# The small half of a rank-160 gate: one full-width pass on four copied weight blocks, or eight matmuls on packed 32-row tiles

## The chip, the cores and the metric

The kernel runs on one core of one Trainium2 chip. The metric is the device time in microseconds (us) of one execution. A core has five engines that run side by side: PE (TensorE, matmuls), DVE (VectorE), ACT (ScalarE), POOL (GpSimd) and SP (SyncE, which here only starts DMAs). Every wait between them is a semaphore.

## The reference, cut to what matters

One layer: `x + attention(layernorm(x)) + experts(layernorm(x))` on 4 sequences of 1024 tokens with 256 channels. The attention is an RWKV-6 block (a recurrence with four heads of 64 and a gate); the experts are eight two-layer networks of which each token uses one.

```
w_in, k_in, v_in, r_in, g_in = five mixtures of x and the token before
g  = tanh(g_in @ Wg1) @ Wg2          # Wg1: 256 x 160, Wg2: 160 x 256
y  = wkv6(r, k, v, w, u)             # the recurrence
yn = (y - mean) / sqrt(var + eps) * gamma + beta      # per head
attention = (yn * g) @ Wo.T
experts   = relu(tokens @ W1[e] + b1[e]) @ W2[e] + b2[e], times the routing probability
```

The gate `g` has rank 160, that is 128 + 32. The change is about how the last 32 of the rank are computed.

## The kernel before, in words

Everything is fp32. The sequences are cut into 8 chunks (c) of 128 tokens, and the four sequences go in two pairs (u), so there are 16 units (u, c), and a unit holds 2 x 128 = 256 tokens (`UN`). The order of work is written out by hand for each engine: a head that normalises the input and computes the codes of the mixtures, a first stage (units (0,0) and (1,0), and the routing of tokens to experts), a loop of 14 halves, and a tail. `half(h)` ends unit (u, c), does the levels of the recurrence of the next unit, prepares unit (u, c+1), and puts two or three tiles of the experts (`tokens`, `hidden`, `down`) in between; halves 1, 7, 10 and 13 hold two tiles, half 0 none, the others three. `LAST` names the four tiles of the tail.

The gate of a unit: `gate_down` multiplies the mixture with `Wg1` into one bank of PSUM (G), 512 columns: 256 for the first 128 of the rank and 256 for the rest. The program's input `Wg1` has been padded to 256 columns, in which the last 32 of the rank stand four times. ACT takes the tanh of all 512 columns into `tg` (L1225) and makes a copy of the second half rounded to float32r (L1229, into the spare columns `tgh` of `con`). DVE's `gate_terms` (L1006) builds from both the tensor `tgx`: the rounded value in two of the four blocks of 32 partitions, and the value less its rounded one in the other two. `wg2x` holds in its four blocks the rounded and the remaining part of the last 32 rows of `Wg2` (made once by DVE in `centred`, L761 and L764). So `gate_up` is, for each of the two sequences, one fp32 matmul for the first 128 (L523) and one float32r matmul over 128 partitions for all products of the parts (L526), both into the bank `BB`. DVE's `gated` (L1000) multiplies `BB` with the normalised output into `z`, PE's `gated_back` (L533) transposes it, ACT copies it (L1272), `output` (L540) multiplies with `Wo`.

In the profile a fp32 matmul leaves two records of PE (x8 for four matmuls), a float32r matmul one.

The normalisation per head goes through POOL: DVE `variance` (L978, L980), POOL `deviation` (L1439, a power), DVE `normed` (L987) and `affine`, then DVE's next `level`. POOL also starts, in its written order, the gathers of expert rows (`tokens`, L1447) and the scatters to the output (`expert_rows`, L1461, and `attention_rows`, L1467); a scatter first waits until the one before it has landed (`after_last_sum`). `level` on PE (L452) and on DVE (L927, L943 to L945) alternate: a level of PE waits for DVE's last row of the level before.

Line 899 (`added`) gives the finished mixture, L357 is a mixture's matmul, L381 and L368 are small matmuls of the decay, L508 the state, L563 and L571 the two layers of the experts.

Of the kernel before, what the change touches and what calls it, by code (L numbers as in the profile page):

```python
# [6 lines left out]
F32 = mybir.dt.float32  # L7
# [26 lines left out]
UN = UB * P  # L34
NU = 2 * NCH
# [12 lines left out]
LOW = SPARE + 1  # L48
NCONST = LOW + 1
# [39 lines left out]
def program(nc, io):  # L89
    with ExitStack() as ctx:  # L90
        def sb(name, shape, dt=F32):
# [10 lines left out]

        wg1 = sb("wg1", [P, CC, 2 * P])
        wg2x = sb("wg2x", [P, C], F32R)
        wg2 = sb("wg2", [P, C])
# [26 lines left out]

        tg = sb("tg", [P, 2, 2 * UN])
        tgx = sb("tgx", [P, 2, UN], F32R)
# [44 lines left out]
            "ba mm m x tA tw tB d km k vm v rm r gm tg th tx gx "  # L179
# [25 lines left out]

        tgh = con[:, TRI:TRI + UN]

# [79 lines left out]
        def tensor_program(pe):  # L287
# [344 lines left out]
            pe.wait_ge(s["w"], 208)  # L632
# [70 lines left out]
        def vector_program(dve):  # L703
# [49 lines left out]
            def centred():  # L753
                mwv = small[:, 48:56]
                wv3 = wv[:, :, :].rearrange("p c (h i) -> p (c h) i", i=HEAD)
                dve.wait_ge(s["w"], 208)
# [3 lines left out]
                raw = sq[:, 0, :]  # L760
                dve.tensor_copy(wg2x[:, :], raw).then_inc(s["gx"])  # L761
                dve.wait_ge(s["gx"], 1)
                at = slice(2 * LORA, 4 * LORA)
                dve.tensor_tensor(wg2x[at, :], raw[at, :], wg2x[at, :].bitcast(F32), ALU.subtract).then_inc(s["gx"])  # L764
# [237 lines left out]
            def gate_terms(u, c):  # L1002

                dve.wait_ge(s["th"], seq(u, c) + 1)
                rest = tg[:, u, UN:2 * UN]
# [671 lines left out]
```

## Time and profile before

| | |
|---|---|
| median of 3 runs | 638.35 us (634.83, 638.35, 644.37) |
| profiled execution | 644.37 us, span from first to last instruction 642.7 us |
| mean granted clock of TensorE | 0.950 of full speed |
| PE busy | 571.5 us, 89% of the span |
| PE weight loads busy | 500.1 us, 78% |
| DVE busy | 454.3 us, 71% |
| ACT busy | 290.0 us, 45% |
| POOL busy | 192.7 us, 30% |

The profiled execution lies 6.0 us over the median, 1.7 us of its time are outside its span. Busy shares are means over stages: in the first 90 us the DMA engines are busy for 91% of the time, between 90 and 150 us PE is busy for 46.1 of 60 us and DVE for 46.7, and between 250 and 350 us PE for 98.1 of 100 us and DVE for 73.1.

### The profile page before, as it was taken

What the parts mean: (1) busy time and instruction counts of PE and PEld (TensorE: products, weight loads), DVE (VectorE), ACT (ScalarE), POOL (GpSimd) and SP (SyncE); (2) the same over time, 40 slices, a digit from 0 to 9 for tenths busy, and PEclk for the clock granted to TensorE, in tenths of its full rate; (3) what the DMA queues carried; (4) which work ended last, traced back from release to release, by engine and by line L of the source; (5) the groups of instructions that cost most, each with busy time, mean ns of one, the idle gap of its engine ahead of it and who ended that gap; (6) DMA issues with size and microseconds to landing.
All of it is one profiled execution on the core that took longest, in us unless ns stands there. A gap on an engine that the chain in (4) does not pass through costs nothing.

```text
span 642.7 us, 18524 instructions
## 1 busy us (share of the span) xinstructions
PE 571.5 (89%) x7250; PEld 500.1 (78%) x7250; DVE 454.3 (71%) x1112; ACT 290.0 (45%) x612; POOL 192.7 (30%) x147
## 2 busy tenths in 40 slices
PE   2799365987899999999999999999899999889984
PEld 1689254876789898989888879888688989778873
DVE  6785578678776868685858686867686868777532
ACT  3576110132355554545463446373536463444451
POOL 4120012003133424252423324343323333322423
PEclk9889585897999999999999999999999999899999
DMA  8988780697132423434232414242423434121332
GB/s 284 266 247 225 188 268 1 201 321 127 25 69 44 90 43 75 60 61 75 40 78 43 83 27 91 43 91 43 68 41 69 66 67 68 26 41 29 51 51 33
DMA packets 60711, 61.36 MB, mean 95 GB/s; under 512 B 5089, under 2 KB 55010, under 8 KB 60482
## 3 DMA queue, kind: packets, MB, share of 16 engines
q1 hardware_dynamic: 47810, 45.37, 27.0%
q0 software_dynamic: 11840, 14.42, 15.4%
q8 instruction: 59, 0.97, 0.6%
q10 hardware_dynamic: 976, 0.38, 0.2%
q14 instruction: 26, 0.21, 0.1%
HBM read 41.42 MB, written 23.07 MB: 100 GB/s over the span
## 4 chain that ended last, share of the span: by engine, by line
PE 68%; DVE 17%; issue 7%; DMA 2%; POOL 2%; SPq 2%; ACT 1%; DVEq 0%; ACTq 0%; POOLq 0%
PE F L571 10%; PE LL L452 8%; PE F L563 7%; PE G L388 6%; PE YB L540 4%; PE G L420 4%; PE YB L497 4%; PE G L357 4%; PE G L404 3%; DVE mix L891 3%; PE YB L495 3%; PE YB L318 2%; DVE K L944 2%; DMA AT<-in_rout 2%; PE YB L533 2%
## 5 line engine op out<-in xcount | busy, mean ns | idle before, releaser
L1461 POOL DMA_INDIRECT out<-ys,dst_row x39 | 65.5, 1679 | 200.3 <-DVE ys L1013 190.5
L891 DVE SCALAR_TENSOR_TENSOR mix<-G,vec,ba 128x256 f32<-128x256 f32 x160 | 69.6, 477 | 12.3 <-PE G L357 12.2
L571 PE MATMUL F<-w,hsT 128*128 x312 | 76.3, 387 | 1.6 <-ACT hsT L1312 1.6
L563 PE MATMUL F<-xsT,w1s 128*128 128x128 f32 x624 | 76.7, 276 | 0.7 <-ACT xsT L1294 0.7
L943 DVE TENSOR_TENSOR R<-R,D 128x256 f32<-128x256 f32 x112 | 51.9, 463 | 35.2 <-issue 26.9
L563 PEld LDWEIGHTS F<-xsT,w1s 128*128 128x128 f32 x624 | 73.9, 192 | 1.9 <-ACT xsT L1294 0.9
L927 DVE COPY_PREDICATED AP_<-msk,LL 128x256 f32<-128x256 uint32 x96 | 51.2, 534 | 29.2 <-PE LL L452 27.1
L1312 ACT ACTIVATE hsT<-F,b1c 128x128 f32<-128x128 f32 x156 | 44.5, 368 | 54.8 <-PE F L563 54.8
L452 PEld LDWEIGHTS LL<-R,K 64*64 64x64 f32 x2560 | 47.4, 140 | 27.2 <-issue 24.1
L452 PE MATMUL LL<-R,K 64*64 64x32 f32 x2560 | 55.7, 226 | 11.9 <-DVE D L945 11.8
L571 PEld LDWEIGHTS F<-w,hsT 128*128 128x128 f32 x312 | 57.1, 190 | 10.3 <-issue 2.0
L899 DVE TENSOR_TENSOR mix<-mix,xnT 128x512 f32<-128x512 f32 x80 | 55.3, 691 | 2.2
L1447 POOL DMA_INDIRECT xs<-xn_d,src_row x39 | 43.6, 1118 | 30.8 <-PE F L552 16.8
L357 PE MATMUL G<-cd,bst 128*128 128x256 f32 x160 | 41.8, 351 | 10.6 <-issue 6.5
L1013 DVE SCALAR_TENSOR_TENSOR ys<-F,of_row,b2t 128x256 f32<-128x256 f32 x39 | 18.8, 482 | 42.6 <-PE F L571 42.0
L944 DVE TENSOR_TENSOR K<-K,D 128x256 f32<-128x256 f32 x112 | 48.8, 436 | 0.0
L1294 ACT ACTIVATE xsT<-F 128x256 f32<-128x256 f32 x39 | 14.9, 383 | 74.8 <-PE F L552 73.5
L1439 POOL TENSOR_TENSOR gn<-gn,small 128x8 f32<-128x8 f32 x16 | 26.7, 1671 | 64.6 <-DVE gn L980 64.6
L1305 ACT ACTIVATE w1s<-w 128x1024 f32 x39 | 41.6, 1068 | 3.3 <-issue 3.2
L357 PEld LDWEIGHTS G<-cd,bst 128*128 128x128 f32 x160 | 26.3, 199 | 16.0 <-issue 6.6
L388 PE MATMUL G<-mix,wk 128*128 128x256 f32 x128 | 34.1, 413 | 3.2 <-ACT D L1202 3.2
L1435 POOL TENSOR_TENSOR ba<-xnT 128x512 f32<-128x512 f32 x16 | 17.4, 1088 | 63.4 <-DVE mix L891 63.1
(153 smaller groups left out, 1131.0 us busy)
## 6 DMA issues: line engine op xcount, KB each, us to landing
cd<-cd_d SPq DMA_DIRECT2D x32, 320.0 KB, 6.3
w<-in_W SPq DMA_DIRECT2D x16, 512.0 KB, 8.5
cd_d<-cd SPq DMA_DIRECT2D x32, 160.0 KB, 3.0
b2t<-in_b SPq DMA_DIRECT2D x39, 128.0 KB
w<-in_x SPq DMA_DIRECT2D x8, 512.0 KB, 9.4
xn_d<-w SPq DMA_DIRECT2D x8, 512.0 KB
out<-in_x SPq DMA_DIRECT2D x8, 512.0 KB, 8.8
out<-res POOLq DMA_DIRECT2D x16, 256.0 KB, 4.6
```

The lines of the kernel that those rows point to most:

```text
L357: i1 = pe.matmul(bk[:, cc * UN:(cc + 1) * UN], bst[:, n, cc * P:(cc + 1) * P], cd[:, u, n, :].bitcast(F32R), start=True, stop=True)
L388: i1 = pe.matmul(bank(u, c, name)[:, co * UN:(co + 1) * UN], w[:, cc, co * P:(co + 1) * P], mixed_in(u, c, n, cc), start=(cc == 0), stop=( ...
L452: i1 = pe.matmul(pairs[at, (h * CC + cc) * UB + b, 0:LEAF // 2], K[rows, u, cc, b, at], now, start=True, stop=True, tile_position=(HEAD * ...
L563: i1 = pe.matmul(FB[:, k * P:(k + 1) * P], w1s[:, cc, k, :], xsT[:, cc, :], start=(cc == 0), stop=(cc == 1))
L571: i1 = pe.matmul(FB[:, 0:C], hsT[:, k, :], w2[:, bass.ds(number[f] * (HC * C) + k * C, C)], start=(k == 0), stop=(k == HC - 1))
L891: i1 = dve.scalar_tensor_tensor(mixed_in(u, c, n, cc), bk[:, cc * UN:(cc + 1) * UN], cvec(LAM + CC * n, cc), ba[:, cc, :, :].rearrange("p ...
L899: dve.tensor_tensor(buf, buf, xunit(u, c, 1), ALU.add).then_inc(s["x"])
L927: dve.copy_predicated(to, m, now.rearrange("p g (n t) -> p g n t", t=B)).then_inc(s["a"])
L943: dve.tensor_tensor(r2, r2, bcast(tt[:, :, 0], B), ALU.mult)
L944: dve.tensor_tensor(k2, k2, bcast(tt[:, :, 1], B), ALU.mult)
L1312: i1 = act.activation(hsT[:, k, :], FB[:, k * P:(k + 1) * P], ACT.Relu, bias=b1c[:, bass.ds(number[f] * HC + k, 1)])
L1461: pool.indirect_dma_start(io["out"], bass.IndirectOffsetOnAxis(dst_row[:, f:f + 1], 0), ys[:, f % 2, :], None, compute_op=ALU.add).then_in ...
```

## The change

Nothing is copied four times or split in parts any more. `Wg1` and `Wg2` come in their own size. The last 32 of the rank are computed on tiles of the PE array. In `gate_down` the 128 tokens of a sequence are cut in four quarters of `QT` = 32; a quarter's matmul has 32 output partitions (a column tile), so that tokens' quarter g lies on partitions 32g to 32g+31 of 64 columns. In `gate_up` the matmul of a quarter contracts over these 32 partitions with a copy of the 32 rows of `Wg2` on the same partitions, and writes the partitions 32g to 32g+31 of `BB` (a tile of 32 rows and 32 columns on the diagonal of the array). ACT's tanh covers 256 + 64 columns. ACT's second copy, DVE's `gate_terms`, `wg2x`, and the semaphores th, tx and gx are gone. `Wg2`'s last rows come by four DMAs of 32 rows in place of one of 128; 16 in place of 13 loads count towards the semaphore w. And in POOL's tail `deviation(0, c)` stands two steps later.

```diff
@@ gate_down (PE)
-                for k in range(2):
-                    for cc in range(CC):
-                        i1 = pe.matmul(bk[:, k * UN:(k + 1) * UN], wg1[:, cc, k * P:(k + 1) * P], mixed_in(u, c, 4, cc), start=(cc == 0), stop=(cc == 1))
+                for cc in range(CC):
+                    pe.matmul(bk[:, 0:UN], wg1[:, cc, 0:P], mixed_in(u, c, 4, cc), start=(cc == 0), stop=(cc == 1))
+
+                for cc in range(CC):
+                    for g in range(4):
+                        i1 = pe.matmul(bk[LORA * g:LORA * (g + 1), UN:UN + UB * QT], wg1[:, cc, P:GR], mixture(u, c, 4)[:, cc, :, QT * g:QT * (g + 1)],
+                                       start=(cc == 0), stop=(cc == 1), tile_position=(0, LORA * g))
@@ gate_up (PE)
-                pe.wait_ge(s["tx"], q + 1)
-                if not q:
-                    pe.wait_ge(s["gx"], 2)
+                pe.wait_ge(s["tg"], q + 1)
...
                 for b in range(UB):
-                    pe.matmul(BB[:, b * C:(b + 1) * C], tg[:, u, b * P:(b + 1) * P], wg2[:, :], start=(b == 0), stop=False)
-
+                    pe.matmul(BB[:, b * C:(b + 1) * C], tg[:, u, b * P:(b + 1) * P], wg2[:, 0, :], start=(b == 0), stop=False)
                 for b in range(UB):
-                    i1 = pe.matmul(BB[:, b * C:(b + 1) * C], tgx[:, u, b * P:(b + 1) * P], wg2x[:, :], start=False, stop=(b == UB - 1))
+                    for g in range(4):
+                        at = slice(QT * g, QT * (g + 1))
+                        i1 = pe.matmul(BB[at, b * C:(b + 1) * C], tg[at, u, UN + QT * b:UN + QT * (b + 1)], wg2[at, 1, :],
+                                       start=False, stop=(b == UB - 1), tile_position=(QT * g, QT * g))
@@ centred (DVE)
-                raw = sq[:, 0, :]
-                dve.tensor_copy(wg2x[:, :], raw).then_inc(s["gx"])
...
-                dve.tensor_tensor(wg2x[at, :], raw[at, :], wg2x[at, :].bitcast(F32), ALU.subtract).then_inc(s["gx"])
@@ gate_terms (DVE), called once for each unit
-                dve.wait_ge(s["th"], seq(u, c) + 1)
-                rest = tg[:, u, UN:2 * UN]
-                dve.scalar_tensor_tensor(tgx[:, u, :], tgh, con[:, LOW:LOW + 1], rest, ALU.mult, ALU.add).then_inc(s["tx"])
@@ gate_down (ACT)
-                act.activation(tg[:, u, :], bank(u, c, "tg")[:, :], ACT.Tanh).then_inc(s["tg"])
-                act.wait_ge(s["tg"], q + 1)
-                if q:
-                    act.wait_ge(s["tx"], q)
-                act.activation(tgh.bitcast(F32R), tg[:, u, UN:2 * UN], ACT.Copy).then_inc(s["th"])
+                act.activation(tg[:, u, :], bank(u, c, "tg")[:, 0:UN + UB * QT], ACT.Tanh).then_inc(s["tg"])
@@ the tail (POOL)
             attention_rows(1, c - 1)
-            deviation(0, c)
             expert_rows(LAST[0])
             tokens(LAST[3])
+            deviation(0, c)
             expert_rows(LAST[1])
@@ loads (SP)
-                    (wg2[:, :], io["Wg2"][0:P, :]), (sq[:, 0, :], io["Wg2"][P:2 * P, :]),
+                    (wg2[:, 0, :], io["Wg2"][0:P, :]), *((wg2[LORA * g:LORA * (g + 1), 1, :], io["Wg2"][P:GR, :]) for g in range(4)),
@@ the host's arrays
-        "Wg1": four(g["a_Wg1"], 1), "Wg2": four(g["a_Wg2"], 0), "Wr": g["f_Wr"], "br": g["f_br"].reshape(E),
+        "Wg1": g["a_Wg1"], "Wg2": g["a_Wg2"], "Wr": g["f_Wr"], "br": g["f_br"].reshape(E),
```

What stands in a row on PE around `gate_up` and `gate_down`, in half 0 (each fp32 matmul counts once here; the shape is that of the output). Before:

```order
L523 MATMUL YB<-wg,tg 128x256 x2
L526 MATMUL YB<-wg2x,tgx 128x256 x2
L452 MATMUL LL<-R,K 64x32 x16
L533 MATMUL YB<-con,z 128x128 x4
L420 MATMUL G<-mix,wg 128x256 x4
L465 MATMUL LL<-R,K 64x64 x8
```

And of the change, where the lines have other numbers (L521 and L525 are `gate_up`, L414 and L418 `gate_down`):

```order
L521 MATMUL YB<-wg,tg 128x256 x2
L525 MATMUL YB<-wg,tg 32x256 x8
L451 MATMUL LL<-R,K 64x32 x16
L533 MATMUL YB<-con,z 128x128 x4
L414 MATMUL G<-mix,wg 128x256 x2
L418 MATMUL G<-mix,wg 32x64 x8
L464 MATMUL LL<-R,K 64x64 x8
```

Two matmuls have become eight small ones in each place, and they stand between groups that use the array whole or in tiles of 64.

The other place is POOL's queue in the tail, from `attention_rows(1, c - 1)` (out<-res) to `expert_rows(LAST[1])`. Before:

```order
L1467 DMA out<-res 128x2x256
L1439 TENSOR_TENSOR gn<-gn,small 128x8
L1461 DMA out<-ys,dst_row 4224x256
L1447 DMA xs<-xn_d,src_row 128x256
L1461 DMA out<-ys,dst_row 4224x256
```

And of the change:

```order
L1449 DMA out<-res 128x2x256
L1443 DMA out<-ys,dst_row 4224x256
L1429 DMA xs<-xn_d,src_row 128x256
L1421 TENSOR_TENSOR gn<-gn,small 128x8
L1443 DMA out<-ys,dst_row 4224x256
```

The power now stands behind one scatter and one gather.

## Rows read from the trace of the kernel before

**Rows 1.** The page, part 4: the chain that ended last, by engine

```profile
PE 68%; DVE 17%; issue 7%; DMA 2%; POOL 2%; SPq 2%; ACT 1%; DVEq 0%; ACTq 0%; POOLq 0%
```

**Rows 2.** Groups of instructions: busy us, mean ns | idle before

```profile
L523 PE MATMUL YB<-wg,tg 128*128 128x256 f32 x64 | 18.9, 420 | 0.0
...
L1229 ACT ACTIVATE con<-tg 128x256 fp32r<-128x256 f32 x16 | 6.7, 416 | 0.5
...
L1006 DVE SCALAR_TENSOR_TENSOR tgx<-con,tg 128x256 fp32r<-128x256 f32 x16 | 7.6, 477 | 0.0
```

**Rows 3.** Timeline of PE, 317 to 326: start us, us, what [idle before]

```profile
317.72 1.13 PE L523 MATMUL YB<-wg,tg 128*128 128x256 f32 x4
...
318.93 1.95 PE L563 MATMUL F<-xsT,w1s 128*128 128x128 f32 x16
322.03 0.67 PE L452 MATMUL LL<-R,K 64*64 64x32 f32 x32 [1.16 <-DVE D L945]
323.14 0.66 PE L533 MATMUL YB<-con,z 128*128 128x128 f32 x4 [0.44 <-DVE z L1000]
323.63 1.89 PE L420 MATMUL G<-mix,wg 128*128 128x256 f32 x8
325.45 0.68 PE L465 MATMUL LL<-R,K 64*64 64x64 f32 x16
326.06 1.99 PE L540 MATMUL YB<-wo,sq 128*128 128x256 f32 x8
```

**Rows 4.** Timeline of PE: matmuls on tiles, and what follows them

```profile
39.06 2.39 PE L318 MATMUL YB<-D,tg 128*32 128x128 f32 x80
41.38 1.95 PE L305 MATMUL LL<-w1s,xnT 128*128 128x8 f32 x16
...
333.19 0.64 PE L508 MATMUL YB<-V,yn 128*64 128x64 f32 x16
333.75 0.50 PE L357 MATMUL G<-cd,bst 128*128 128x256 f32 x2
```

**Rows 5.** Timeline of PE, 355 to 367, no idle time named

```profile
355.65 0.67 PE L452 MATMUL LL<-R,K 64*64 64x32 f32 x32
356.42 0.65 PE L533 MATMUL YB<-con,z 128*128 128x128 f32 x4
...
365.64 0.64 PE L508 MATMUL YB<-V,yn 128*64 128x64 f32 x16
366.34 0.50 PE L357 MATMUL G<-cd,bst 128*128 128x256 f32 x2
```

**Rows 6.** Timeline of DVE in the same half as rows 3

```profile
320.14 1.74 DVE L945 TENSOR_TENSOR D<-D 128x16 f32<-128x16 f32 x1
```

**Rows 7.** Timelines of DVE and PE in half 0

```profile
134.16 0.48 DVE L1006 SCALAR_TENSOR_TENSOR tgx<-con,tg 128x256 fp32r<-128x256 f32 x1
...
154.15 2.07 PE L523 MATMUL YB<-wg,tg 128*128 128x256 f32 x4
```

**Rows 8.** Timeline of DVE in the head, the end of the weights' preparation

```profile
39.44 0.29 DVE L761 CAST wg2x<-sq 128x256 fp32r<-128x256 f32 x1
39.76 0.42 DVE L764 TENSOR_TENSOR wg2x<-sq,wg2x 64x256 fp32r<-64x256 f32 x1
```

**Rows 9.** Timelines in the tail: POOL, then DVE, then PE

```profile
606.68 1.67 POOL L1439 TENSOR_TENSOR gn<-gn,small 128x8 f32<-128x8 f32 x1 [1.69 <-DVE gn L980]
609.04 1.66 POOL L1461 DMA_INDIRECT out<-ys,dst_row  x1 [0.69 <-issue]
611.00 1.04 POOL L1447 DMA_INDIRECT xs<-xn_d,src_row  x1 [0.30 <-issue]
...
608.63 0.69 DVE L987 TENSOR_TENSOR yn<-YB,gn 128x512 f32<-128x512 f32 x1
...
612.04 0.67 PE L452 MATMUL LL<-R,K 64*64 64x32 f32 x32 [0.32 <-DVE D L945]
613.14 1.99 PE L571 MATMUL F<-w,hsT 128*128 x8 [0.43 <-ACT hsT L1312]
```

More of the change, by code:

```diff
@@ L34 @@
 UN = UB * P
+QT = P // 4
 NU = 2 * NCH
@@ L47 @@
 SPARE = 3 * P
-LOW = SPARE + 1
-NCONST = LOW + 1
+NCONST = SPARE + 1
 RANK8 = 0
@@ L101, in program @@
         wk, wr, wv, wo = (sb(n, [P, CC, C]) for n in ("wk", "wr", "wv", "wo"))
-        wg1 = sb("wg1", [P, CC, 2 * P])
-        wg2x = sb("wg2x", [P, C], F32R)
-        wg2 = sb("wg2", [P, C])
+        wg1 = sb("wg1", [P, CC, GR])
+        wg2 = sb("wg2", [P, 2, C])
         vec = sb("vec", [P, NVEC])
@@ L131, in program @@
         V = sb("V", [P, 2, UB, C])
-        tg = sb("tg", [P, 2, 2 * UN])
-        tgx = sb("tgx", [P, 2, UN], F32R)
+        tg = sb("tg", [P, 2, UN + UB * QT])
         tw = sb("tw", [UB * TDR, P])
@@ L177, in program @@
             "cr0 cr1 "
-            "ba mm m x tA tw tB d km k vm v rm r gm tg th tx gx "
+            "ba mm m x tA tw tB d km k vm v rm r gm tg "
             "ru lev a gr big spread "
@@ L204, in program @@
         ident = con[:, IDN:IDN + P]
-        tgh = con[:, TRI:TRI + UN]
         aT = AT[:, 0].rearrange("p h c b n -> p (h c b n)")
@@ L630, in tensor_program @@
                     ln_logits(j - 1)
-            pe.wait_ge(s["w"], 208)
+            pe.wait_ge(s["w"], 256)
             mixed(0, 0, 0)
@@ L755, in centred @@
                 wv3 = wv[:, :, :].rearrange("p c (h i) -> p (c h) i", i=HEAD)
-                dve.wait_ge(s["w"], 208)
+                dve.wait_ge(s["w"], 256)
                 dve.tensor_reduce(mwv, wv3, AX.X, ALU.add).then_inc(s["step"])
@@ L759, in centred @@
                 dve.tensor_scalar(mwv, mwv, 1.0 / HEAD, None, ALU.mult).then_inc(s["step"])
-                raw = sq[:, 0, :]
-                dve.tensor_copy(wg2x[:, :], raw).then_inc(s["gx"])
-                dve.wait_ge(s["gx"], 1)
-                at = slice(2 * LORA, 4 * LORA)
-                dve.tensor_tensor(wg2x[at, :], raw[at, :], wg2x[at, :].bitcast(F32), ALU.subtract).then_inc(s["gx"])
                 dve.wait_ge(s["step"], 3)
@@ L1000, in gated @@
                 dve.tensor_tensor(flat(z), flat(yn), BB[:, :], ALU.mult).then_inc(s["z"])
-            def gate_terms(u, c):
-                dve.wait_ge(s["th"], seq(u, c) + 1)
-                rest = tg[:, u, UN:2 * UN]
-                dve.scalar_tensor_tensor(tgx[:, u, :], tgh, con[:, LOW:LOW + 1], rest, ALU.mult, ALU.add).then_inc(s["tx"])
             def expert_out(f):
@@ L1020, in half @@
                 added(u, c + 1, 0)
-                gate_terms(*v)
                 mixed(u, c + 1, 1)
@@ L1102, in vector_program @@
             at_rows(0)
-            gate_terms(0, 0)
             mixed(1, 0, 1)
@@ L1125, in vector_program @@
             c = NCH - 1
-            gate_terms(1, c)
             levels(1, c, 0, 1)
@@ L1373, in scalar_program @@
             exponentials()
-            act.wait_ge(s["w"], 208)
+            act.wait_ge(s["w"], 256)
             decay_down(0, 0)
@@ L1641, in constants @@
     con[:, SPARE] = 1 + TOK + a
-    con[:, LOW] = -(a // LORA % 2)
     msk = np.zeros((P, len(LEVELS), LEAF), np.uint32)
@@ L1659 @@
     vec = np.concatenate([col(g[n]) for n in ("a_miu_x", "a_td_miu", "a_u", "a_lam")], axis=1)
-    four = lambda w, axis: np.concatenate([w] + 3 * [np.take(w, range(P, GR), axis)], axis)
     arrays = {
```

## The prediction, made before the changed kernel had run

> **What bounds the kernel now.** I read the chain that ended last first: 68% of it is PE and 17% DVE [rows 1], so a microsecond of PE counts unless PE waits right behind it, and one of ACT or DVE counts only where PE waits for it. Then the timeline of PE through one half of the loop, looking at what stands before and behind the gate's two groups; what the reader is to see is that there is hardly an idle entry. The groups of instructions say the same of the wait that the change removes: the matmuls L523, which wait for `gate_terms` now and for the tanh afterwards, have 0.0 us of idle time before them in all 16 units [rows 2]. So the shorter way from ACT to `gate_up` is worth nothing by itself. Last I read the tail on POOL, DVE and PE side by side, because there a step is moved in a queue.
>
> **gate_down: two full matmuls less, eight small ones more.** The four matmuls L420 take from 323.63 to 325.45, 1.82 us, 0.455 each [rows 3]. Two go: -0.91. The new ones write 32 partitions and 64 columns. The nearest row is L318, the same tile shape (128*32) with 128 columns: 80 records, which the array takes four at a time, so 20 rounds in 41.38 - 39.06 = 2.32 us, 0.116 a round [rows 4]. With 64 columns a round should take half, 0.058. Eight matmuls are 16 records, 4 rounds: 0.23 us. To that comes a change of the array's shape. Its price: L465 and L508 both have 16 records of 64 columns in pairs, 8 rounds, 0.464 us at 0.058; they take 0.61 (325.45 to 326.06) and 0.56 (333.19 to 333.75) [rows 3, 4]; what is left, 0.15 and 0.10, is one change each. With 0.125 the new group is 0.36 us, and gate_down saves 0.55 us a unit. The bounds: 0.30 saved if the small matmuls run as slowly as L465 (0.61), 0.65 if neither a change nor a floor shows.
>
> **gate_up: two float32r matmuls less, eight fp32 ones more.** L523 and L526 together take from 317.72 to 318.93, 1.21 us [rows 3]; two fp32 matmuls at 0.455 are 0.91 of it, so the two float32r ones that go are worth 0.30. The new ones are 16 records of 256 columns. If four diagonal tiles run together as the four column tiles of L318 do, a round takes 2 x 0.116 = 0.232, four rounds 0.93. Now the array also changes its shape twice, from whole to tiles of 32 and back: 0.25. Together 1.18 us, so gate_up costs 0.88 us more a unit; call it 0.90. The lower bound is +0.55 (no change of shape seen, rounds at 0.213); the upper bound, with no two at a time, stands among the rivals. No row here has a tile of 32 rows, so this is the term I know least.
>
> **What of this reaches the end, in a half.** In 14 halves PE pays +0.90 and gets back 0.55. Behind gate_up comes a wait: from level 6 (355.65) to gated_back (356.42) pass 0.77 us where the 32 records of L452 elsewhere take 0.60; the missing 0.17 is DVE's `z`, which doesn't depend on when PE arrives, as BB was ready long before [rows 5]. So 0.17 of the +0.90 is hidden. Net +0.90 - 0.17 - 0.55 = +0.18 a half, 14 halves: +2.5 us. In three halves (the one shown, and others at 456 and 556) a small DVE instruction lasts 1.74 us [rows 6] and PE waits 1.16 and 0.44 us behind gate_up [rows 3]: there the whole +0.90 is hidden, 0.73 more each: -2.2. In half 0 the gate's matmuls run at 2.07 us in place of 1.13 [rows 7, 3], the lower level of the clock: once +0.9 more. DVE's 0.48 and ACT's 0.42 us a unit [rows 2] are mostly beside PE: `gate_terms` stands behind the mixture that decay_down waits for, and ahead of the next one, and shows only in the four halves with two tiles, where the mixture's matmul L357 starts 0.70 us after L508 instead of 0.56 [rows 5, 4]: 4 x 0.14 = 0.6 us gained. Loop: +2.5 - 2.2 + 0.9 - 0.6 = +0.6. If my reading of what hides it is wrong, it is +4.9 (14 x 0.35) at most and -2 at least.
>
> **First stage and head.** Between 90 and 150 us DVE and PE bound in turn. `gate_terms(0, 0)` stands in an unbroken row of DVE's work on the chain: -0.4. gate_down(1, 0) saves its 0.55 in half 0's beginning on PE's side, and the 0.48 of `gate_terms` there [rows 7] leads to the same next mixture, so I count one of them: -0.5. gate_down(0, 0) is hidden by DVE. In the head the two instructions that build wg2x, 0.29 and 0.42 us, the second running while the next is issued, stand on the chain: -0.65 [rows 8]. The three more DMA starts on SP come when the loads of weights are under way; nothing reads these before 72 us. I count nothing for them; if SP's later stores of codes slip, it is +1. Together -1.5.
>
> **The tail.** `deviation(0, c)` ran at 606.68, and `normed` on DVE followed at 608.63. Now it is queued behind a scatter that could not start before 609.04 (it waits until the scatter before it has landed) and a gather at 611.00 that lasts 1.04 [rows 9]. So it starts at 612.05, ends at 613.72, and `normed` starts at 613.75, 5.1 us later. Queued behind `normed` on DVE are `affine` and level 4, and for level 4 PE waits with level 5, at 612.04, already with 0.32 us of idle time [rows 9]. So PE stands still for 5.1 us more. Later only the 0.43 us before L571 is given back [rows 9]. Cost: +4.6 us. In this standstill gate_up(0, c)'s +0.90 is hidden, and the last gate_up lies beside the last normalisation, which PE waits for anyway. What hid the power before was PE's and DVE's other work; a nothing here would need the scatter's landing 4 us sooner.
>
> **The sum.** +0.6 - 1.5 + 4.6 = +3.7 us against the profiled execution of 644.37 us: 648.1. That execution was 6.0 us over the median of 638.35, and none of my terms depends on why. I rather take a little off for the bounds below gate_down (small tiles may do better than my changes of shape), and say **+3 us: 641.3 us**. About 2%, 12.8 us, is what a measurement of this kernel can tell from no change.
>
> **Rivals.** *The row tiles don't run together.* Every group with row tiles here (L452, L381, L436) sends each row tile to a PSUM bank of its own: the level's pairs by h to the two halves of LL, the decay by b to the two halves of G2. The new gate_up sends four row tiles to one bank, BB, on different partitions. If the array then takes one at a time, eight matmuls of 256 columns cost 8 x 0.455 = 3.64 us in place of 0.93: +2.7 us a unit, in 14 halves +38 us: about 679 us, slower. It decides from the point at which the new group's 0.93 has become 1.6: 14 x 0.7 more is then the 9.8 us that are missing to 2%. For it speaks that the row tiles' output was kept apart with care; against it that the column tiles of L318, which share a bank on different partitions, run four at a time [rows 4]. I give 0.07.
> The Trainium skill, TensorEngine Tiling (Array Packing), section Restrictions and Gotchas, says that different row tiles cannot access the same PSUM bank simultaneously. By that rule the time would be this rival's 679; no row of the kernel before shows such a case.
> *Two tiles at a time.* As L508 and L465 run in pairs, 8 rounds of 0.232: +0.93 a unit, 14 halves +13 us: 654 us. 0.08.
> *The tail costs nothing and the freed DVE time counts.* If a scatter lands sooner or PE finds other work, the 4.6 us go, and if PE's waits for a level of DVE, such as the 1.16 and the 0.32 [rows 3, 9], some ten of which lie in the loop, each shrink by the 0.48 of `gate_terms`, 4.8 more: 641.3 - 9.4 = 632 us; either alone 637. 0.12 for these, 0.03 for more.
> *Nothing but the wait is changed* (the tiles cost as much as the parts did): then head, first stage and tail count, 638.35 - 1.5 + 4.6 = 641.5; it lies within my forecast.
>
> **How the numbers follow.** My case holds 0.70, between 636 and 647, of which half of the width is how far medians of three runs wander (634.83 to 644.37 before). The range takes in the relief below and the pairs above: 634 to 655; left out are the row tiles one at a time and the rest below. Faster by over 2% needs 625.6: 0.04. Slower by over 2% is the two upper rivals, 0.15, with a little for an unknown price of the new tiles: 0.16. Within 2%: 0.80.
>
> **What would show it.** L525 (new, x16 records a unit) from its start to the next group 1.1 to 1.3 us; 3.7 there is the first rival, 2.1 the second. L414 and L418 together 1.2 to 1.35 instead of 1.82. No L1006 or L1229. The interval between the same groups of successive halves longer by 0 to 0.4 us. In the tail POOL's power behind the gather, DVE's L987 idle for some 5 us before it, and PE's level 5 behind it with as much. I am wrong if the halves change by more than 0.5 us, or if the tail is no longer than before.

## The result, and the profile after

The changed kernel took 647.5 us (median of 4 runs, 644.9 to 649.6); the kernel before, on the same chip, 637.55 us (4 runs, 634.8 to 644.4). The ratio is 1.0167, with a 95% interval of 1.0139 to 1.0195: the change costs 9 to 12 us. That is less than 2% and plainly more than nothing. The time lies inside the range that was forecast, but more than three times as far from the kernel before as the "+3 us" said, and outside the forecast's own 636 to 647.

The profiled execution of the changed kernel took 645.12 us with a span of 643.8 us and a mean granted clock of 0.954. The profiled execution of before took 644.37. So the two profiles differ by 0.75 us where the medians differ by 10. That difference is the first thing to explain: a sum that is made against the one profile can look right and be wrong.

The page of the changed kernel, part 1 (busy us, share, instructions) and part 4 (the chain that ended last, answering to [rows 1]):

```profile
PE 573.7 (89%) x7666; PEld 490.5 (76%) x7666; DVE 440.9 (68%) x1094; ACT 280.6 (44%) x596; POOL 193.5 (30%) x147
...
PE 74%; DVE 11%; SPq 5%; issue 4%; DMA 3%; POOL 1%; ACT 0%; DVEq 0%; ACTq 0%; POOLq 0%
```

DVE is 13.4 us less busy and ACT 9.4 us, and none of it has come out at the end: PE, which was the bound, is 2.2 us more busy. SP's share of the chain is 5% here and was 2%, but that is not a mark of the change: it is 4% in one later profile with the old gate and 2% in two of the changed kernel.

The groups of the gate in the changed kernel, each form apart (busy us, mean ns | idle before), answering to [rows 2]:

```profile
L521 PE MATMUL YB<-wg,tg 128*128 128x256 f32 x64 | 18.9, 420 | 0.0
L525 PE MATMUL YB<-wg,tg 32*32 32x256 f32 x256 | 17.7, 393 | 0.0
L414 PE MATMUL G<-mix,wg 128*128 128x256 f32 x64 | 17.6, 400 | 2.5 <-DVE mix L894 2.5
...
L418 PE MATMUL G<-mix,wg 128*32 128x64 f32 x256 | 7.1, 231 | 0.0
```

The idle time before `gate_up` is 0.0 as it was, so the shorter way from the tanh brought nothing there. The timeline of PE in the changed kernel, in the same half as [rows 3] (start us, us, what):

```profile
316.63 1.13 PE L521 MATMUL YB<-wg,tg 128*128 128x256 f32 x4
317.69 1.06 PE L525 MATMUL YB<-wg,tg 32*32 32x256 f32 x16
318.69 2.05 PE L563 MATMUL F<-xsT,w1s 128*128 128x128 f32 x16
320.67 0.67 PE L451 MATMUL LL<-R,K 64*64 64x32 f32 x32
321.27 0.66 PE L533 MATMUL YB<-con,z 128*128 128x128 f32 x4
321.76 1.03 PE L414 MATMUL G<-mix,wg 128*128 128x256 f32 x4
322.72 0.43 PE L418 MATMUL G<-mix,wg 128*32 128x64 f32 x16
323.08 0.68 PE L464 MATMUL LL<-R,K 64*64 64x64 f32 x16
...
354.84 0.66 PE L533 MATMUL YB<-con,z 128*128 128x128 f32 x4
```

`gate_up` now takes from 316.63 to 318.69, 2.06 us instead of 1.21; its eight tiles take 1.00 of it, start to start. `gate_down` takes from 321.76 to 323.08, 1.32 instead of 1.82. `gated_back` comes 0.60 us behind the level instead of 0.77 [rows 5]: the 0.17 that DVE's `z` had cost is covered. One thing is new: the experts' group L563 lasts 1.98 us, start to start, where it lasts 1.88 behind the old `gate_up`. Sum: +0.85 - 0.50 - 0.17 + 0.10 = +0.28. From one `gated_back` (L533) to the next, 321.27 to 354.84, pass 33.57 us; before, from 323.14 [rows 3] to 356.42 [rows 5], it was 33.28.

The tail of the changed kernel, POOL, then DVE, then PE, answering to [rows 9]; then its windows around the standstill (PE, PEld, DVE, ACT and POOL busy us with instructions, granted clock, DMA share, GB/s):

```profile
603.34 1.64 POOL L1443 DMA_INDIRECT out<-ys,dst_row  x1 [3.72 <-DMA out<-res]
605.28 1.04 POOL L1429 DMA_INDIRECT xs<-xn_d,src_row  x1 [0.30 <-issue]
606.31 1.72 POOL L1421 TENSOR_TENSOR gn<-gn,small 128x8 f32<-128x8 f32 x1
...
608.07 0.69 DVE L982 TENSOR_TENSOR yn<-YB,gn 128x512 f32<-128x512 f32 x1 [4.79 <-POOL gn L1421]
...
611.46 1.08 PE L451 MATMUL LL<-R,K 64*64 64x32 f32 x32 [4.42 <-DVE D L940]
612.47 3.66 PE L571 MATMUL F<-w,hsT 128*128 x8
615.97 0.60 PE L533 MATMUL YB<-con,z 128*128 128x128 f32 x4
```

```profile
611.40:616.00 4.60, 4.54 (x41) 3.76 (x42) 1.69 (x5) 0.00 (x0) 0.00 (x0) 0.51 0.02 4
```

The power stands behind scatter and gather, `normed` waits 4.79 us for it, PE stands still for 4.42 us behind that. All of this is as forecast. What was not: when PE goes on, its granted clock is 0.51, so the lower of its two levels, and L571 takes 3.66 us where it took 1.99 [rows 9].

### The profile page after: what moved, and what is told of

The parts are those of the page before. It is cut to its first block, busy times and chain, and to the rows that moved or that the text cites. A ratio compares the mean times of both kernels' runs of the same rounds, so it can differ in the third digit from the quotient of the medians.

```text
span 643.8 us, 19310 instructions
## 1 busy us (share of the span) xinstructions
PE 573.7 (89%) x7666; PEld 490.5 (76%) x7666; DVE 440.9 (68%) x1094; ACT 280.6 (44%) x596; POOL 193.5 (30%) x147
## 3 DMA queue, kind: packets, MB, share of 16 engines
q8 instruction: 62, 1.02, 0.6%
## 4 chain that ended last, share of the span: by engine, by line
PE 74%; DVE 11%; SPq 5%; issue 4%; DMA 3%; POOL 1%; ACT 0%; DVEq 0%; ACTq 0%; POOLq 0%
PE F L571 11%; PE F L563 10%; PE LL L451 7%; PE G L383 7%; PE YB L540 4%; PE G L352 4%; PE G L399 4%; PE YB L496 4%; PE YB L494 2%; PE YB L521 2%; PE YB L525 2%; SPq L1562 2%; PE G L414 2%; DVE mix L886 2%; PE YB L313 2%
## 5 line engine op out<-in xcount | busy, mean ns | idle before, releaser
L563 PEld LDWEIGHTS F<-xsT,w1s 128*128 128x128 f32 x624 | 73.7, 192 | 7.3 <-issue 5.4
L571 PE MATMUL F<-w,hsT 128*128 x312 | 78.0, 394 | 0.8 <-ACT hsT L1294 0.8
L563 PE MATMUL F<-xsT,w1s 128*128 128x128 f32 x624 | 78.1, 278 | 0.7 <-ACT xsT L1276 0.7
L938 DVE TENSOR_TENSOR R<-R,D 128x256 f32<-128x256 f32 x112 | 50.1, 447 | 25.7 <-issue 19.0
L571 PEld LDWEIGHTS F<-w,hsT 128*128 128x128 f32 x312 | 58.2, 193 | 10.1 <-issue 1.4
L1429 POOL DMA_INDIRECT xs<-xn_d,src_row x39 | 44.3, 1135 | 32.1 <-PE F L552 18.3
```

Source lines behind the costliest of these rows:

```text
L563: i1 = pe.matmul(FB[:, k * P:(k + 1) * P], w1s[:, cc, k, :], xsT[:, cc, :], start=(cc == 0), stop=(cc == 1))
L571: i1 = pe.matmul(FB[:, 0:C], hsT[:, k, :], w2[:, bass.ds(number[f] * (HC * C) + k * C, C)], start=(k == 0), stop=(k == HC - 1))
L938: dve.tensor_tensor(r2, r2, bcast(tt[:, :, 0], B), ALU.mult)
```

## The experiments

The change has two parts, the gate and the place of one instruction in POOL's tail. Twelve runs were made, four to a chip, each beside the kernel before; some repeat a kernel on another chip. In the edits below a line with - is of the kernel that is named as the start.

### The two parts apart

**The kernel before, once more**, for a second profile of it.

> The kernel before, unchanged, for a second profile. The first profiled execution took 644.37 us, and three halves of its loop each hold a DVE instruction of 1.74 us (L945) behind which PE waits 1.16 and 0.44 us. If these belong to that execution and not to the kernel, this profile is near 636 us and has none of them, and the three halves last 33.3 us as the others. If they belong to the kernel, they are here again. Ratio 1.000 within 0.003 either way.

Measured: 640.23 us (634.6 to 643.4, 12 runs), ratio 0.9977 (0.9945 to 1.0009). The profiled execution took 642.57 us, and it holds two DVE instructions of 1.75 us; they come back further down.

**The tail alone**, from the kernel before:

```diff
             attention_rows(1, c - 1)
-            deviation(0, c)
             expert_rows(LAST[0])
             tokens(LAST[3])
+            deviation(0, c)
             expert_rows(LAST[1])
```

> The kernel before with POOL's power for unit (0, 7) moved behind the scatter and the gather, and nothing else. Theory A (the tail is the larger part): PE stands still 4.4 us, its clock falls for some 4 us behind that, together 6.5 us, ratio 1.010. Theory B (the tiles cost more than I said and the tail is small): 4.6 us at most, ratio 1.007, and the rest of the 10 us is in gate_only.

Measured: 648.25 us (645.4 to 651.3, 6 runs), ratio 1.0118 (1.0076 to 1.0159). By the ratio the tail alone costs 7.6 us, on the other chip below 6.9, more than the 4.6 of the prediction. PE in the tail of the kernel before, second profile:

```profile
609.95 0.67 PE L452 MATMUL LL<-R,K 64*64 64x32 f32 x32 [0.30 <-DVE D L945]
611.08 1.99 PE L571 MATMUL F<-w,hsT 128*128 x8 [0.45 <-ACT hsT L1312]
612.90 0.60 PE L533 MATMUL YB<-con,z 128*128 128x128 f32 x4
```

and with the tail's change alone, first PE, then the window behind the standstill (columns as above):

```profile
615.02 1.08 PE L452 MATMUL LL<-R,K 64*64 64x32 f32 x32 [5.33 <-DVE D L945]
616.03 3.78 PE L571 MATMUL F<-w,hsT 128*128 x8
619.60 1.06 PE L533 MATMUL YB<-con,z 128*128 128x128 f32 x4
```

```profile
615.00:620.00 5.00, 4.98 (x42) 4.11 (x43) 1.80 (x6) 0.00 (x0) 0.00 (x0) 0.50 0.01 3
```

Up to here the two executions agree within 0.05 us (the last L533 of the loop starts at 589.03 and 589.07), so the rows can be compared as they stand. Level 5 is 5.07 us late, the standstill as forecast. `gated_back` behind it is 6.70 us late. The further 1.6 us, and 0.5 more up to the next `gated_back`, are the clock: from 605 to 610 us it was 1.00, from 615 to 620 it was 0.50.

**The gate alone**: the changed kernel with `deviation(0, c)` back at its old place.

```diff
             attention_rows(1, c - 1)
+            deviation(0, c)
             expert_rows(LAST[0])
             tokens(LAST[3])
-            deviation(0, c)
             expert_rows(LAST[1])
```

> The changed kernel with the power where it was before: the gate's tiles alone. Theory A: +0.3 us in each of 14 halves, less some 2 us in head and first stage: +2 to +4 us, ratio 1.003 to 1.006, halves with three expert tiles last 33.57 us in place of 33.27. Theory B: +5 us or more, ratio 1.008 or more.

Measured: 640.42 us (638.5 to 644.1, 12 runs), ratio 1.0013 (0.9986 to 1.0039).

**The whole change again**, on this chip.

> The changed kernel as it is, beside the others: ratio 1.0167 within 0.003. If the two parts add up, this is the product of the ratios of tail_only and gate_only; Theory A says they add up to within 1 us.

Measured: 646.39 us (645.5 to 647.2, 6 runs), ratio 1.0096 (1.0063 to 1.0128). On a third chip the three kernels were run once more:

> The changed kernel, now beside its two parts and tiles_first on one chip. Its two ratios so far are 1.0167 and 1.0096, with the kernel before at 637.55 and at 640.6 us. Theory F: the kernel before loses up to four times 1.75 us an execution to held DVE instructions and the changed one only 1.0 us for each, so the ratio is high (1.015) where the kernel before is at 636 and low (1.010) where it is at 640. Rival: the ratio doesn't follow the level of the kernel before.

> The gate's tiles alone, again. By Theory F the ratio is 1.004 to 1.006 if the kernel before is at 636 us here, and 1.001 if it is at 640. Profile: halves of 33.57 us.

> The tail alone, again: ratio 1.011 to 1.012 whatever the level of the kernel before, as both lose as much in the loop. PE stands still for 5.3 us and the first L571 behind that lasts 3.8 us.

Measured: whole change 646.42 us (5 runs), 1.0123 (1.0073 to 1.0173); gate alone 639.65 us (12 runs), 1.0044 (1.0013 to 1.0075); tail alone 644.77 us (6 runs), 1.0108 (1.0059 to 1.0158). So the tail is by far the larger part of the loss, and in medians the gate is worth 0.1 to 0.4%. The odd thing is that in the profiles the gate adds 0.3 us to each half with three expert tiles, 3.5 us or 0.6% over the loop.

### What in the gate costs

**Only gate_up changed**: gate alone, but `gate_down`, the padded `Wg1` and the tanh over 512 columns as before, and `gate_up` reading its quarters from these columns.

```diff
-                for cc in range(CC):
-                    for g in range(4):
-                        i1 = pe.matmul(bk[LORA * g:LORA * (g + 1), UN:UN + UB * QT], wg1[:, cc, P:GR], mixture(u, c, 4)[:, cc, :, QT * g:QT * (g + 1)],
-                                       start=(cc == 0), stop=(cc == 1), tile_position=(0, LORA * g))
+                for k in range(2):
+                    for cc in range(CC):
+                        i1 = pe.matmul(bk[:, k * UN:(k + 1) * UN], wg1[:, cc, k * P:(k + 1) * P], mixed_in(u, c, 4, cc), start=(cc == 0), stop=(cc == 1))
...
-                        i1 = pe.matmul(BB[at, b * C:(b + 1) * C], tg[at, u, UN + QT * b:UN + QT * (b + 1)], wg2[at, 1, :],
+                        i1 = pe.matmul(BB[at, b * C:(b + 1) * C], tg[at, u, UN + P * b + QT * g:UN + P * b + QT * (g + 1)], wg2[at, 1, :],
```

> The changed kernel with the power where it was, and with gate_down as it was before (512 columns, the last 32 of the rank on all four blocks of partitions), from which the tiles of gate_up read their quarter. Theory A (the price of the tiles lies in gate_up, and is +0.85 with another 0.10 in the group behind it, less 0.17 for the hidden wait, and gate_down's tiles give back 0.50): a half with three expert tiles lasts 33.27 + 0.78 = 34.05 us, ratio about 1.013. Theory B (each half's change comes from the loss of time on DVE and ACT, or from a drift): 33.6 us as in gate_only.

Measured: 646.27 us (4 runs), ratio 1.0153 (1.0123 to 1.0183). Two successive `gated_back` in PE's timeline (L529 in this kernel):

```profile
289.14 0.66 PE L529 MATMUL YB<-con,z 128*128 128x128 f32 x4
...
323.21 0.66 PE L529 MATMUL YB<-con,z 128*128 128x128 f32 x4
```

A half takes 34.07 us, against 33.27 before and 33.57 in the gate alone. The two halves of the gate's change are thus +0.80 and -0.50.

**The tiles first**: gate alone, and in `gate_up` the eight small matmuls ahead of the two full ones.

```diff
                 for b in range(UB):
-                    pe.matmul(BB[:, b * C:(b + 1) * C], tg[:, u, b * P:(b + 1) * P], wg2[:, 0, :], start=(b == 0), stop=False)
-                for b in range(UB):
                     for g in range(4):
                         at = slice(QT * g, QT * (g + 1))
-                        i1 = pe.matmul(BB[at, b * C:(b + 1) * C], tg[at, u, UN + QT * b:UN + QT * (b + 1)], wg2[at, 1, :],
-                                       start=False, stop=(b == UB - 1), tile_position=(QT * g, QT * g))
+                        pe.matmul(BB[at, b * C:(b + 1) * C], tg[at, u, UN + QT * b:UN + QT * (b + 1)], wg2[at, 1, :],
+                                  start=(b == 0), stop=False, tile_position=(QT * g, QT * g))
+                for b in range(UB):
+                    i1 = pe.matmul(BB[:, b * C:(b + 1) * C], tg[:, u, b * P:(b + 1) * P], wg2[:, 0, :], start=False, stop=(b == UB - 1))
```

> gate_only with the eight tile matmuls of gate_up ahead of its two full ones, so that they stand next to level 5, which uses tiles of 64, and the array goes to its whole shape once and not twice. If a change between tiles of 64 and of 32 is free, a half saves 0.2 us (33.37 in place of 33.57) and the ratio to the kernel before falls from 1.0013 to 0.997. If each change of the tile's size costs the same as one to the whole array, nothing moves.

> tiles_first beside gate_c: its half is 33.37 against 33.57 us in the profiles, so it should be 14 x 0.2 = 2.8 us or 0.4% under gate_c. If it is not, a saved 0.2 us a half doesn't reach the end.

Measured: 636.89 us (635.3 to 638.2, 12 runs), ratio 1.0015 (0.9999 to 1.0032), and on the other chip 637.68 us (12 runs), 0.9999 (0.9975 to 1.0023), 0.31% under the gate alone beside it, in place of 0.4%. PE's timeline:

```profile
314.55 0.67 PE L451 MATMUL LL<-R,K 64*64 64x32 f32 x32
315.15 1.06 PE L523 MATMUL YB<-wg,tg 32*32 32x256 f32 x16
316.14 1.13 PE L526 MATMUL YB<-wg,tg 128*128 128x256 f32 x4
317.11 1.95 PE L563 MATMUL F<-xsT,w1s 128*128 128x128 f32 x16
```

`gate_up` takes 1.96 us instead of 2.06, and L563 behind it 1.88 again instead of 1.98: a half takes 33.37 us, 0.20 less. Between the level's tiles of 64 and the gate's tiles of 32 nothing shows; with the full matmuls first the array changes between tiles and its whole shape three times up to L563, with the tiles first once. The two changes fewer go with the 0.20 us, so about 0.1 us each. The ratio to the kernel before did not fall to the 0.997 that was expected: on this chip the kernel before itself took 636.21 us, where it took 640.6 beside the gate alone.

### What in the tail costs

**Behind the scatter alone**: from the kernel before, the power one place later, not two.

```diff
             attention_rows(1, c - 1)
-            deviation(0, c)
             expert_rows(LAST[0])
+            deviation(0, c)
             tokens(LAST[3])
```

> The kernel before with the power one step later in POOL's tail, behind the scatter alone, and ahead of the gather. tail_only let PE stand still 5.33 us at level 5 and run at half the clock behind it, 7.2 us in all. If the queue alone makes the price, the power starts at 608.6 instead of 609.9, the standstill is 4.1 us and all of it costs 5.9. If the price of the clock has a step between these two lengths, the groups behind the standstill keep their 1.99 us (L571) and it costs 3.8 us.

Measured: 643.12 us (638.2 to 645.4, 8 runs), ratio 1.0101 (1.0071 to 1.0132). POOL, then PE, in its tail:

```profile
600.61 1.64 POOL L1461 DMA_INDIRECT out<-ys,dst_row  x1 [4.12 <-DMA out<-res]
601.65 2.31 POOL L1439 TENSOR_TENSOR gn<-gn,small 128x8 f32<-128x8 f32 x1
...
607.39 0.93 PE L452 MATMUL LL<-R,K 64*64 64x32 f32 x32 [4.21 <-DVE D L945]
608.25 3.35 PE L571 MATMUL F<-w,hsT 128*128 x8
```

The scatter's wait for `out<-res` alone, without the gather, brings a standstill of 4.21 us and again a long L571. The interval between the `gated_back` around it is 28.85 us, against 23.87 in the kernel before and 30.53 with both moved past: of 6.7 us the scatter makes 5.0 and the gather 1.7. Expected were 5.9 us if the clock falls and 3.8 if it does not; the clock fell, and the interval came 0.9 under the first figure, while the ratio makes 6.4 us.

### Why the kernel before wanders

In its profile three instructions of 128x16 lasted 1.74 us [rows 6], and the prediction took that as a trait of the kernel. The second profile of the same kernel has two such halves. They are the same halves as two of the first profile's three: counted from the first `gated_back` of the loop, the ninth and the twelfth interval; the fifth had one in the first profile alone. So the second profile answers neither "of this execution" nor "of the kernel": the places belong to the kernel, and whether the instruction is held there to the execution. DVE and POOL there, first a held one (start 451.85), then one that isn't:

```profile
451.85 1.76 DVE L945 TENSOR_TENSOR D<-D 128x16 f32<-128x16 f32 x1
...
451.48 1.02 POOL L1447 DMA_INDIRECT xs<-xn_d,src_row  x1 [0.30 <-issue]
452.52 1.05 POOL L1435 TENSOR_TENSOR ba<-xnT 128x512 f32<-128x512 f32 x1
...
319.71 0.17 DVE L945 TENSOR_TENSOR D<-D 128x16 f32<-128x16 f32 x1
...
319.44 1.23 POOL L1447 DMA_INDIRECT xs<-xn_d,src_row  x1 [0.30 <-issue]
320.69 1.06 POOL L1435 TENSOR_TENSOR ba<-xnT 128x512 f32<-128x512 f32 x1
```

The held one ends at 453.61, POOL's `difference` (L1435) at 453.57. Where the gather takes 1.23 us and `difference` comes later, the same instruction takes 0.17. In the 13 profiles in which `difference` stands behind the gather there are 14 held cases and 116 others in which this instruction starts beside the gather. In all 14 it starts 0.37 to 0.38 us behind the gather's start, and the gather takes 1.00 to 1.02 us; in all 116 it starts 0.19 to 0.31 us behind, and the gather takes 1.17 to 1.28. So less than 0.1 us in how the two engines stand to each other goes with 1.6 us of waiting. Which of the two, the later start or the shorter gather, is cause and which effect, the rows don't show. The Trainium skill, SBUF — State Buffer, section Who interferes with whom, says that VectorE and GpSimd share a pair of ports as an exclusive lock, and that a VectorE instruction with two SBUF inputs contends with a GpSimd one that reads SBUF, the one issued first blocking the other. That an instruction of DVE waits to the very end of POOL's agrees with a lock; that it does so although it started 0.67 us ahead of `difference` does not agree with the order, unless something of POOL's was issued earlier than its row shows.

A held instruction can cost more than itself. PE behind the second one of that profile, and the window there (columns as above):

```profile
554.11 0.67 PE L452 MATMUL LL<-R,K 64*64 64x32 f32 x32 [1.17 <-DVE D L945]
555.22 0.66 PE L533 MATMUL YB<-con,z 128*128 128x128 f32 x4 [0.44 <-DVE z L1000]
555.71 3.35 PE L420 MATMUL G<-mix,wg 128*128 128x256 f32 x8
```

```profile
555.00:560.00 5.00, 4.78 (x29) 3.60 (x30) 1.29 (x6) 1.47 (x3) 0.00 (x0) 0.66 0.02 5
```

PE stood still for 1.6 us in two pieces, then L420 took 3.35 us where it takes 1.89 in other halves, at a granted clock of 0.66 in these 5 us: 1.7 us more, on top of the 1.75 of the half before. That happened in all three profiles of the old gate that had an instruction held so late in the loop; behind the held ones at 320 and 454 in the first profile the clock stayed at 1.00 and L420 took 1.89 [rows 3].

**Theory and test.** If `difference` stands ahead of the scatter in POOL's queue, nothing is held there, and the kernel before gets faster and steadier:

```diff
+                if h and c + 1 + u < NCH:
+                    difference(1 - u, c + 1 + u)
...
-                if c + 1 + u < NCH:
+                if not h and c + 1 + u < NCH:
                     difference(1 - u, c + 1 + u)
```

> The kernel before with POOL's difference (L1435) ahead of the second scatter of a half and not behind the gather. In the traces every half in which a 128x16 instruction of DVE lasts 1.75 us has the gather at 1.00 us with L1435 right behind it, and DVE goes on when L1435 ends. Theory C (a gather holds DVE and the tensor instruction behind it prolongs that): no DVE instruction over 1.2 us in the loop, all halves with three tiles 33.3 us, the spread of the times narrower, ratio 0.995 to 0.999. Rival D (the gather alone holds DVE): stalls of about 0.7 us stay. Rival E (the stall is not POOL's): 1.75 us again, ratio 1.000.

Measured: 640.5 us (640.2 to 642.2, 6 runs), ratio 1.0078 (1.0054 to 1.0102), so slower; no instruction of 128x16 was held, and the runs lie within 2.1 us of each other. The gain is turned round because another one is held instead, in nearly every half. POOL, DVE and PE in one of them:

```profile
315.45 1.03 POOL L1435 TENSOR_TENSOR ba<-xnT 128x512 f32<-128x512 f32 x1 [1.59 <-DVE mix L891]
...
315.61 1.16 DVE L943 TENSOR_TENSOR R<-R,D 128x256 f32<-128x256 f32 x1
...
317.35 0.67 PE L452 MATMUL LL<-R,K 64*64 64x32 f32 x32 [0.57 <-DVE D L945]
```

L943 takes 1.16 us where it takes 0.42 elsewhere, and PE waits 0.57 us for its level: the half takes 33.83 us instead of 33.27, in eight of the nine three-tile intervals between two `gated_back` of the loop. In the ninth L943 took 0.92 and the interval 33.24. This shows that `difference` alone, without a gather beside it, holds an instruction of DVE, and here DVE's started 0.16 us behind it, which agrees with the order of issue above. It doesn't show what holds the 128x16 one in the old order.

### All profiles in one table

The times between successive `gated_back` (L533; L529 in one kernel) show where each execution spent its time. Worked out from the first rows of these groups; the loop is the sum of 13 intervals, the next one holds the tail's standstill.

| kernel | first at | loop | held, and what it cost | next interval |
|---|---|---|---|---|
| before, first profile | 157.59 | 433.5 | 3, and once the clock: 7.0 | 23.86 |
| before, second profile | 155.85 | 433.2 | 2, and the clock twice: 6.7 | 23.87 |
| tail alone | 155.64 | 433.4 | 2, and the clock twice: 7.0 | 30.53 |
| tail alone, other chip | 157.90 | 426.4 | none | 30.59 |
| behind the scatter | 156.11 | 426.5 | none | 28.85 |
| the whole change | 156.22 | 430.0 | none | 29.79 |
| whole, second and third | 156.21, 156.95 | 431.6, 430.8 | 2 and 1: 1.6 and 0.8 | 29.59, 29.49 |
| gate alone | 157.47 | 431.9 | 2: 1.9 | 24.33 |
| gate alone, other chip | 156.56 | 430.0 | none | 24.38 |
| tiles first | 155.47 | 427.6 | none | 24.26 |
| tiles first, other chip | 155.96 | 430.0 | 2: 2.4 | 24.27 |
| only gate_up | 155.50 | 436.6 | none | 24.74 |
| difference early | 155.86 | 430.6 | L943 in eight | 23.84 |

The kernel before has two kinds of loop: 426.5 us where nothing is held, 433 to 434 in the executions with held instructions and a low clock (behind a held instruction in the twelfth interval, and in two of them also in half 0, where L420 took 3.50 and 3.52 us in place of 1.91 and the first interval 32.1 and 32.2 in place of 30.6; nothing is held there). That is most of the way by which its runs wander, 633 to 644 us; before and behind the loop the profiles differ by up to 2.3 and 1 us. An undisturbed execution of it would be 155.9 + 426.5 + 23.9 + 18.3 + 9.4 (to the end) + 1.7 (outside the span) = 635.7 us, which is an estimate from these rows. By the same sum the whole change is 155.9 + 430.0 + 29.8 + 18.3 + 9.5 + 1.3 = 644.8, the tiles first 155.9 + 427.6 + 24.3 + 18.3 + 9.5 + 1.3 = 636.9 (measured 636.89 and 637.68), the gate alone 639.5 (measured 640.42 and 639.65). For the whole change 647.5, 646.39 and 646.42 were measured, so its usual execution is 1.6 to 2.7 us longer than this sum, of which held instructions explain 1.6 and 0.8 in two profiles. No version was measurably faster than the kernel before; the tiles first and the power at its old place come to the same time within the interval, with weights that the program takes in their own size (on the chip the last 32 rows of `Wg2` still lie on all four blocks of partitions).

## Why the prediction was wrong, by its own steps

**What bounds the kernel: right.** PE was and is the bound, and in the loop the wait in front of `gate_up` was worth nothing and the time taken from DVE and ACT bought nothing.

**gate_down: right within 0.05.** Forecast 0.55 saved a unit, measured 0.50, and confirmed by the kernel with only `gate_up` changed.

**gate_up: right within 0.05, and one term missing.** Forecast +0.90, measured +0.85. The rival of one tile at a time, to which [rows 4] was the only witness against, is out: the 16 records of L525 take 1.00 us, start to start, not 3.64, and that includes a change of shape. That rival would have made it 679 us. The Trainium skill, TensorEngine Tiling (Array Packing), section Restrictions and Gotchas, says that different row tiles cannot access the same PSUM bank simultaneously. The trace doesn't agree for this case, with four row tiles on four different groups of 32 partitions of one bank at 1.00 us. Two at a time, 1.86, is out too. The prediction priced two changes of shape inside `gate_up`; the one back to the whole array shows in the group behind it, L563, as 0.10 more. A half became 0.30 longer (33.57 against 33.27), not 0.18: the loop's net term is +3.5 undisturbed, not +2.5. Of the 0.14 to be gained in a half with two tiles, 0.13 shows in two of the loop's three such intervals (32.33 and 32.32 for 32.16, so +0.17 and not +0.30) and nothing in the third (32.41 for 32.00).

**The held instructions: wrong, and the step that matters most for the sum.** The prediction took the three as fixed, let them hide 2.2 us of the tiles' cost, and made its sum against an execution that they and the clock had made 7.0 us longer. Its +3 was then put on the median. Per held instruction the hiding is real: in the gate alone such a half takes 34.58 and 34.56 us instead of 33.57, so 1.0 more, where the kernel before loses 1.75; 0.74 hidden, as forecast (0.73). But whether they come differs from execution to execution: the changed kernel's own profiles have 0, 2 and 1 of them. And the profiled execution of before had lost another 1.7 us to the clock behind its third, which no profile with the new gate lost. By the estimate of 635.7 us the median of before on the first chip, 637.55, holds some 2 us of the 7.0; so most of what the tiles were to hide behind is not in the time against which the change is measured. That the median holds only some of it is worked out from this estimate; no profile shows a median execution. The prediction noted that the execution lay 6.0 us over the median and went on with "none of my terms depends on why"; the -2.2 did.

**First stage: more than forecast. Head: not seen.** Forecast -1.5, of which -0.9 in the first stage and -0.65 in the head. The head ends where the first mixture's matmul starts: between 70.90 and 72.84 us in the six profiles of the old gate and between 70.72 and 73.64 in the eight with the new one, so 0.65 could not be seen in it and isn't. From that matmul to the level of the recurrence ahead of half 0's `gate_up` pass 80.18 to 80.84 us in the six, and 78.54 to 79.12 in six of the eight (80.09 and 80.22 in the other two): 1.1 to 2.3 less. One of these six is the kernel with only `gate_up` changed, which has the old `gate_down`; so the gain comes mainly from the work taken off DVE and ACT. Half 0's `gate_up` at the lower clock then costs 1.24 more (3.67 us from 151.67 to 155.34 in the changed kernel, 2.43 from 154.15 to 156.58 before), which is 0.4 over a usual half's 0.85, where the forecast has 0.9. Up to the first `gated_back` about 1.0 us is left in most executions (84.74 to 85.06 before, 83.63 to 83.88 in five of the eight), and against the scatter of the head it drowns: the first `gated_back` starts at 155.6 to 157.9 and at 155.5 to 157.5 us.

The prediction counted SP's loads at nothing, and they are not. In the changed kernel, then in the kernel before, SP's issues of these weights:

```profile
20.74 5.99 SPq L1562 DMA_DIRECT2D wg<-in_Wg  x5
```

```profile
20.38 1.75 SPq L1580 DMA_DIRECT2D wg<-in_Wg  x1
22.18 1.60 SPq L1580 DMA_DIRECT2D sq<-in_Wg  x1
```

Five starts take 5.99 us and two took 3.35; over all profiles it is 4.02 to 5.99 us for five and 2.7 to 3.4 for two. They stand ahead of the stores of codes. In the changed kernel's profile the chain goes from these loads to a store of codes that SP issued at 31.60 us, whose transfer ended at 37.9, and from there to ACT and to DVE's next codes (L738), at 38.73 us; before, these come at 37.90, behind PE and ACT. So DVE is 0.83 us late, gets back 0.65 where the two instructions for wg2x are gone, and is 0.18 late afterwards (L731 at 43.73 for 43.55). In this pair of profiles the loads ate the head's gain; for the other executions no run tells it apart.

**The tail: right in its mechanism, mis-sized.** Queue, wait and standstill came as forecast (level 5 comes 5.07 us late, forecast 5.1). The term that is missing is the clock: behind the standstill PE runs at 0.50 for several us, and the tail costs 7.2 and 7.4 alone in the two profiles (two intervals against those of before), instead of 4.6. This is the term that was mis-sized. In the whole change it costs 5.4 (29.79 against 24.38 in the gate alone; 5.1 to 5.3 by the other two profiles), mainly because `gate_up(0, c)` is hidden in the standstill; that hiding was forecast. With the 0.5 that the gate adds in this interval the whole is +5.9 against before.

**The sum.** Undisturbed against undisturbed: loop +3.5, tail +5.9, end about 0.1, head within its scatter: +9.5 us of span, or 9.1 with the 0.4 us less that lie outside it, where the ratio gives 8.9 to 12.4. Against the forecast of +3 the misses are +2.9 in the loop (3.5 for 0.6, of which 2.2 is what the held instructions were to hide), +1.3 in the tail, +1.5 for head and first stage, which this sum takes as equal, and the 0.7 that the prediction took off at its end, for small tiles that might do better than its sum. On the other two chips the same ratio makes 6.1 and 7.8 us. The likely reason is that before had more held instructions there (medians 640.6 and 637.5 for 635.7 undisturbed). But the third chip's kernel before is at the level of the first's, 637.48 and 637.55, and the ratios are 1.0123 and 1.0167; the intervals overlap, and held instructions can't be counted in executions that were not profiled. So this stays open. Held instructions come with either gate (3, 2, 2, 0 and 0 in five profiles with the old one, 0, 2, 2, 1, 2, 0, 0, 0 in the new one's); with the new gate the clock didn't fall behind any, and the loop lost at most 2.4 us to them instead of 7.0. That need not be a trait of the gate: with the old one the clock fell only behind those of the twelfth interval, three of three, and with the new one none came there (they came in the ninth and eleventh). Not settled either is when a standstill brings the clock down: 4.2 to 5.4 us in the tail did in all six profiles that have it, 1.6 us in two pieces did at 555 and did not at 323.

## What to carry to other kernels

Before a sum is made against a profile, compare that execution with the median, and if it is longer, find the intervals that made it longer; a term that rests on such an interval is worth nothing in another execution. A standstill of the array can cost more than its length, as the work behind it may run at half the clock: here 2 us on top of 5. A gain on the engines that are not the bound shows only in a stage where they are: here at least 1.1 us in the first stage of most executions and nothing in the loop. And on a kernel bound by PE, taking work from the other engines at the price of PE time loses, even where the new matmuls do just what they were costed at.

## What the hardware showed that was not expected

- Four row tiles of 32x32 on the diagonal, writing four different groups of 32 partitions of one PSUM bank, run together: 16 fp32 records of 256 columns in 0.99 to 1.00 us.
- A change between tiles and the whole array costs about 0.1 us, a part of it in the group behind (L563 1.98 in place of 1.88 us); two such changes fewer saved 0.20 us a half, and between tiles of 64 and tiles of 32 nothing shows.
- A DVE instruction of 0.17 us takes 1.75 where it starts 0.37 to 0.38 us behind POOL's gather (14 cases) and not where it starts 0.19 to 0.31 us behind (116 cases); the gather then takes 1.00 to 1.02 us instead of 1.17 to 1.28, and the instruction ends with POOL's next one of 128x512. The halves in which it happens are nearly the same each time; whether it happens differs from execution to execution.
- Five DMA starts on SP, one of 128 rows and four of 32, took 4.02 to 5.99 us where two of 128 rows took 2.7 to 3.4.
